# Attention with relative bias plus a gated feed-forward layer on eight cores: shift rows a tick sooner, constant key rows in mid-pair, the projection bias carried by the row of softmax sums

**Profile.** The page is one execution under the profiler, slowest core; times in us unless marked ns, Lnnn a source line. Parts: engine busy times, 40 slices in busy tenths (PEclk is TensorE's granted clock), DMA queues, the critical chain, the costliest instruction groups (busy, mean ns, idle before and its releaser), DMA issues.

```text
span 88.8 us, 3079 instructions; the slowest of 8 cores (87.4 to 88.8 us)
## 1 busy us (share of the span) xinstructions
PE 81.1 (91%) x1264; PEld 48.7 (55%) x1264; DVE 67.4 (76%) x205; ACT 60.2 (68%) x98; POOL 23.4 (26%) x56
## 2 busy tenths in 40 slices
PE   5999899999999899999699999998999899896950
PEld 2425644436535344386355687545768798843940
DVE  4585198998599998989967989995959106997590
ACT  0948772965959999469658879897497972059730
POOL 7903817984961000010010037010010500000000
PEclk9999999999999999999999999999999999999999
DMA  0860197874499658258846346000000000000003
GB/s 21 183 157 10 11 69 200 105 176 100 45 156 251 162 52 141 27 97 180 122 82 52 101 83 65 2 7 6 0 7 0 7 0 0 7 0 0 0 2 116
DMA packets 8876, 6.23 MB, mean 70 GB/s; under 512 B 2813, under 2 KB 8830, under 8 KB 8862
## 3 DMA queue, kind: packets, MB, share of 16 engines
q1 hardware_dynamic: 8526, 5.84, 36.9%
q10 hardware_dynamic: 336, 0.20, 0.7%
HBM read 4.53 MB, written 1.48 MB: 68 GB/s over the span
## 4 chain that ended last, share of the span: by engine, by line
PE 57%; DVE 15%; ACT 11%; issue 10%; DMA 3%; POOL 0%; DVEq 0%
PE ps_max L591 11%; PE ps_exp L651 8%; PE ps_max L552 6%; PE ps_out L709 6%; ACT probs L893 6%; DVE ps_max L1110 5%; PE ps_misc L709 3%; DMA q_stack<-shift_rows 3%; PE ps_exp L568 3%; PE ps_exp L658 3%; PE ps_max L846 2%; PE ps_out L802 2%; PE ps_exp L675 2%; PE ps_exp L562 2%; PE ps_max L746 1%
## 5 line engine op out<-in xcount | busy, mean ns | idle before, releaser
L1110 DVE CUSTOM_DVE_ANT_0 ps_max<-ps_max,bias_tab 128x512 f32<-128x512 f32 x64 | 42.9, 715 | 5.6 <-PE ps_max L591 4.7
L893 ACT ACTIVATE probs<-ps_exp 128x1024 f32<-128x1024 f32 x28 | 28.5, 1023 | 9.7 <-PE ps_exp L658 9.4
L591 PE MATMUL ps_max<-k_stack,q_stack 96*32 96x512 bf16 x256 | 27.7, 384 | 0.7 <-DVE maxes L1110 0.3
L651 PE MATMUL ps_exp<-q_stack,k_stack 116*32 116x512 bf16 x224 | 24.2, 381 | 0.9 <-DMA q_stack<-shift_rows 0.8
L658 PE MATMUL ps_exp<-band_tab,bc_bits 96*32 96x144 bf16 (+2 forms) x224 | 17.4, 240 | 0.0
L709 PE MATMUL ps_out<-probs,v_sb 128*32 128x256 f32 (+1 forms) x176 | 15.3, 399 | 0.0
L591 PEld LDWEIGHTS ps_max<-k_stack,q_stack 96*32 96x32 bf16 x256 | 7.9, 94 | 12.3 <-DVE maxes L1110 7.2
L1297 POOL CAST shift_parts<-maxes 128x8 bf16<-128x8 f32 x8 | 1.5, 189 | 35.5 <-issue 29.2
L658 PEld LDWEIGHTS ps_exp<-band_tab,bc_bits 96*32 96x32 bf16 x224 | 8.7, 98 | 3.0
L651 PEld LDWEIGHTS ps_exp<-q_stack,k_stack 116*32 116x32 bf16 x224 | 8.6, 95 | 2.8 <-DMA q_stack<-shift_rows 1.9
L1110 DVE DVE_READ_ACCUMULATOR2_ANT maxes<- 128x1 f32 x64 | 9.0, 141 | 0.0
(11 more groups left out here) (142 smaller groups left out, 116.5 us busy)
## 6 DMA issues: line engine op xcount, KB each, us to landing
bias_tab<-bias_line_dram SPq DMA_DIRECT2D x8, 128.0 KB, 4.9
k_stack<-k_image SPq DMA_DIRECT2D x6, 96.0 KB, 3.2
q_stack<-q_image SPq DMA_DIRECT2D x12, 48.0 KB, 3.1
band_tab<-band_line_dram SPq DMA_DIRECT2D x6, 60.0 KB, 3.3
band_tab<-band_line_dram SPq DMA_DIRECT2D x3, 120.0 KB, 4.1
q_stack<-qconst SPq DMA_DIRECT2D x2, 144.0 KB
w_sb<-weights SPq DMA_DIRECT2D x2, 128.0 KB, 4.0
y<-y_sb SPq DMA_DIRECT2D x2, 128.0 KB, 1.8
```

Of the source, the lines that this page charges most:

```text
L591: mm = pe.matmul(ps_max[n % 2][c * CHUNK:(c + 1) * CHUNK, :], q_stack[0:MAX_ROWS, 2 * p + a, first:first + CHUNK], k_stack[0:MAX_ROWS, p, ...
L651: pe.matmul(ps_exp[e % 2][c * CHUNK:(c + 1) * CHUNK, a, :], k_stack[0:EXP_ROWS, p, first:first + CHUNK], q_stack[0:EXP_ROWS, 2 * p + a, :] ...
L893: nc.scalar.activation(probs[g % 2][:, p % 2, :, kb, :], ps_exp[e % 2][:, :, :], ACT.Exp).then_inc(exped, 1)
L1110: nc.vector.tensor_tensor_reduce(ps_max[n % 2][:, :], ps_max[n % 2][:, :], window, 1.0, -3.0e38, ALU.add, ALU.max, maxes[p % 2][:, a, qb:q ...
```

**Old kernel.**

| | before |
|---|---|
| median of 3 runs | 90.36 us (90.23 to 92.68) |
| profiled execution: its own time | 90.65 us |
| its span, slowest core (core 7) | 88.8 us (all cores 87.4 to 88.8) |
| mean granted TensorE clock of core 7 | 0.998 |
| PE busy | 81.1 us, 1264 matmuls |
| DVE busy | 67.4 us |
| ACT busy | 60.2 us |
| POOL busy | 23.4 us |

**Reference program.**

```python
def proj(w, b):
    y = jnp.einsum('blc,dc->bld', x, w) + b
    return y.reshape(Bx, Lx, HEADS, HEAD_DIM).transpose(0, 2, 1, 3)
q = proj(wq, bq); k = proj(wk, bk); v = proj(wv, bv)
scores = jnp.einsum('bhqd,bhkd->bhqk', q, k) / np.sqrt(HEAD_DIM)
bias = rel_bias[bucket_ids]                   # by distance query - key, 32 buckets
attn = jax.nn.softmax(scores + bias[None], axis=-1)
out = jnp.einsum('bhqk,bhkd->bhqd', attn, v)
out = out.transpose(0, 2, 1, 3).reshape(Bx, Lx, C)
return jnp.einsum('blc,dc->bld', out, wo) + bo
...
xr = mu_r * x + (1.0 - mu_r) * x_prev         # x_prev: the token before
xk = mu_k * x + (1.0 - mu_k) * x_prev
r = jax.nn.sigmoid(jnp.einsum('btc,dc->btd', xr, W_r))
k_act = jnp.square(jax.nn.relu(jnp.einsum('btc,dc->btd', xk, W_k)))
out = r * jnp.einsum('btc,dc->btd', k_act, W_v)
...
x = x + attention(layernorm(x)); x = x + ffn(layernorm(x))
```

**Patch.**

- `LOADED_LAG` goes: the transpose of shift rows of pairs 2 to 6 stands at tick 8(p+1)+1, behind that tick's exponent scores and ahead of its `p_v`; ACT's copy moves with it and stands ahead of the exponential of that tick.
- ACT writes the constant key rows of pair p at tick 8p+4 (`KEYS_TICK`) instead of 8p.
- The constant of the output projection is made for one row only, the row of sums: `bias_cols` is a 128x32 tile with bv in column 8 and zeros elsewhere, `sums_row` has its one in column 8, so the two matmuls give 32x128 instead of 128x128, zero but for row 8. POOL adds it to the first 32 rows of the last stack of `wo_packed` after the shift split of pair 6; there the normalised sum (which is 1) multiplies it in the projection. `x_acc` goes, DVE adds `x_in`. PE waits for `wo_biased` instead of `wo_loaded`.
- Fillers: 1 instead of 5 after the bias line and 1 between the two halves of the transposes, none at ticks 1 and 10, 12 instead of 10 before the feed-forward layer.
- SP issues each of the three large late loads one pair later. `prepare_ffn_weights` on POOL moves from after pair 5 to after pair 6.
- The norm interleaves the two halves in all steps. In the feed-forward layer ACT runs the first half's relu ahead of the second half's `scale_before`, and DVE takes `k_act` of a half right behind its `z_mixed`.

The diff, cut to its core:

```diff
@@ -103,13 +103,14 @@
-WARM_START, WARM_NORM, WARM_STACKS, WARM_FIRST_TILE, WARM_FFN = 12, 5, 2, 2, 10
+WARM_START, WARM_NORM, WARM_STACKS, WARM_FIRST_TILE, WARM_FFN = 12, 1, 2, 2, 12
 PIECES = ((1, 0, HALF), (1, HALF, LEN), (0, 0, P), (0, P, LEN))
 K_PIECES, FIRST_Q_PIECES = 2, 3
-NORM_SKEW, NORM_ESTIMATED = 1, 4
+NORM_SKEW = 1
+WARM_HALVES = 1
 QUAD = 32
@@ -124,11 +125,12 @@
 TILES = 2 * NB
 MAX_TICKS = PAIRS * TILES
-SHIFT_LAG, LOADED_LAG, EXP_LAG = 2, 3, 6
+SHIFT_LAG, EXP_LAG = 2, 6
 DIRECT_PAIRS = (0, 1, PAIRS - 1)
 FIRST_LOADED = 2
 FIRST_EXPS = (11, 13, 15, 17, 20, 22, 24, 27)
 EXP_UNITS = PAIRS * NB
+KEYS_TICK = 4
 SELECT_TICK, V_TICK, PROJ_BIAS_TICK = 2, 6, 10
@@ -368,7 +369,7 @@
         def shift_pair_at(t):
             for p in range(PAIRS):
-                if t == TILES * (p + 1) - 1 + (SHIFT_LAG if p in DIRECT_PAIRS else LOADED_LAG):
+                if t == TILES * (p + 1) - 1 + SHIFT_LAG:
                     return p
@@ -532,11 +533,11 @@
                     load_tab(p + FIRST_PAIRS)
                 load_shift(p)
-                if p == FIRST_LOADED:
+                if p == FIRST_LOADED + 1:
                     load_band(2)
-                elif p == FIRST_LOADED + 1:
+                elif p == FIRST_LOADED + 2:
                     sp.dma_start(wo_packed[:, :, :], wo_rows).then_inc(wo_loaded, 16)
-                elif p == FIRST_LOADED + 2:
+                elif p == FIRST_LOADED + 3:
                     sp.dma_start(w_sb[:, FR:FV + 1, :], weights[:, FR:FV + 1, :]).then_inc(ffn_loaded, 16)
@@ -738,7 +734,8 @@
                 if blk % HALF_NB == HALF_NB - 1:
                     mm.then_inc(xn_transposed, 1)
+                    if blk < NB - 1:
+                        keep_warm(ps_max[0][:, :], WARM_HALVES)
             pe.wait_ge(wq_scaled, 1)
@@ -794,8 +791,6 @@
                         if part == PARTS - 1:
                             mm.then_inc(selected, 1)
-                if 1 <= t < FIRST_EXPS[0] and t not in SELECT_TICKS and t not in V_TICKS:
-                    keep_warm_chunks(spare_bank)
                 if t in V_TICKS:
@@ -806,15 +801,16 @@
                 if t == PROJ_BIAS_TICK:
                     pe.wait_ge(bias_ready, 1)
-                    pe.matmul(ps_misc[:, 0:DIM], bv_wide[:, :], w_sb[:, WO, :], start=True, stop=False)
-                    pe.matmul(ps_misc[:, 0:DIM], ones_row[:, :], bo_sb[:, :],
+                    pe.matmul(ps_misc[0:QUAD, 0:DIM], bias_cols[:, :], w_sb[:, WO, :], start=True, stop=False)
+                    pe.matmul(ps_misc[0:QUAD, 0:DIM], sums_row[:, :], bo_sb[:, :],
                               start=False, stop=True).then_inc(proj_bias_done, 1)
                 p = shift_pair_at(t)
-                if p is not None and p not in DIRECT_PAIRS:
-                    transpose_shift(p)
                 e = exp_unit_at(t)
                 if exp_unit_at(t - 1) is not None:
                     exp_scores(exp_unit_at(t - 1), 1)
+                if p is not None and p not in DIRECT_PAIRS:
+                    transpose_shift(p)
                 if e is not None:
@@ -825,7 +821,7 @@
             pe.wait_ge(shift_placed, 2 * len(DIRECT_PAIRS))
-            pe.wait_ge(wo_loaded, 16)
+            pe.wait_ge(wo_biased, 1)
             pe.wait_ge(o_normed, 1)
@@ -983,7 +979,7 @@
             act.wait_ge(k_scale_ready, 1)
             for t in range(TICKS):
-                if t % TILES == 0 and t < MAX_TICKS:
+                if t % TILES == KEYS_TICK and t < MAX_TICKS:
                     p = t // TILES
@@ -1014,18 +1010,28 @@
             nc.scalar.preload_act_table_set("exp_and_others")
             act.wait_ge(ffn_weights_ready, 1)
-            for half in range(HALVES):
+            def copy_z(half):
                 act.wait_ge(zn_transposed, half + 1)
                 nc.scalar.activation(z_t[:, half * HALF + 1:(half + 1) * HALF + 1], in_bank(half),
                                      ACT.Copy).then_inc(z_t_ready, 1)
+            def scale_before(half):
                 act.wait_ge(z_t_ready, half + 1)
                 nc.scalar.activation(z_before[:, half * HALF:(half + 1) * HALF], z_t[:, half * HALF:(half + 1) * HALF],
                                      ACT.Copy, scale=mu_less[:, 0:1]).then_inc(z_before_ready, 1)
-            for half in range(HALVES):
+            def relu(half):
                 act.wait_ge(fk_projected, half + 1)
                 nc.scalar.activation(k_relu[:, half * HALF:(half + 1) * HALF], ps_max[half][:, 0:HALF],
                                      ACT.Relu).then_inc(k_relu_ready, 1)
+            copy_z(0)
+            scale_before(0)
+            copy_z(1)
+            relu(0)
+            scale_before(1)
+            relu(1)
             for half in range(HALVES):
@@ -1077,20 +1083,14 @@
                 norm_steps = (lambda half, b: arrive(half), statistics, aggregate, add_epsilon, square,
                               times_less_half, newton_step, scale)
-                def run(half, at):
-                    if at > 1:
-                        dve.wait_ge(norm_chain[half], chained[half])
-                    norm_steps[at](half, slice(half * HALF_NB, (half + 1) * HALF_NB))
-                for n in range(NORM_ESTIMATED + NORM_SKEW):
+                for n in range(len(norm_steps) + NORM_SKEW):
                     for half in range(HALVES):
-                        if 0 <= n - NORM_SKEW * half < NORM_ESTIMATED:
-                            run(half, n - NORM_SKEW * half)
-                for half in range(HALVES):
-                    for at in range(NORM_ESTIMATED, len(norm_steps)):
-                        run(half, at)
+                        at = n - NORM_SKEW * half
+                        if 0 <= at < len(norm_steps):
+                            if at > 1:
+                                dve.wait_ge(norm_chain[half], chained[half])
+                            norm_steps[at](half, slice(half * HALF_NB, (half + 1) * HALF_NB))
             def maximum(n):
@@ -1199,25 +1199,23 @@
                 for step in steps + (multiply_last,):
                     step(half, HALVES, 1 + half)
-            dve.wait_ge(x_acc_ready, 1)
             def add_attention(half):
                 blocks = slice(half * HALF_NB, (half + 1) * HALF_NB)
                 dve.wait_ge(out_projected, half + 1)
-                nc.vector.tensor_tensor(x1[:, blocks, :], proj_banks(half)[:, :, 0:DIM], x_acc[:, blocks, :],
+                nc.vector.tensor_tensor(x1[:, blocks, :], proj_banks(half)[:, :, 0:DIM], x_in[:, blocks, :],
                                         ALU.add).then_inc(x1_ready, 1)
             norm(add_attention, lambda half: dve.wait_ge(x1_ready, half + 1), x1, zn, zn_ready)
             for half in range(HALVES):
                 cols = slice(half * HALF, (half + 1) * HALF)
                 dve.wait_ge(z_before_ready, half + 1)
                 nc.vector.scalar_tensor_tensor(z_mixed[:, cols], z_t[:, half * HALF + 1:(half + 1) * HALF + 1],
                                                col_sb[:, 3:4], z_before[:, cols], ALU.mult, ALU.add
                                                ).then_inc(z_mixed_ready, 1)
-            for half in range(HALVES):
-                cols = slice(half * HALF, (half + 1) * HALF)
                 dve.wait_ge(k_relu_ready, half + 1)
@@ -1274,7 +1274,8 @@
                 nc.gpsimd.memset(v_sb[:, :, GH * g:GH * (g + 1), row:row + 1], 1.0).then_inc(v_filled, 1)
             pool.wait_ge(col_loaded, 16)
-            nc.gpsimd.tensor_copy(bv_wide[:, :], col_sb[:, 2:3].to_broadcast([P, P])).then_inc(bias_ready, 1)
+            link(nc.gpsimd.memset(bias_cols[:, :], 0.0))
+            nc.gpsimd.tensor_copy(bias_cols[:, HD:HD + 1], col_sb[:, 2:3]).then_inc(bias_ready, 1)
             pool.wait_ge(near_copied, 1)
@@ -1302,12 +1303,12 @@
             split_shift(0)
             fill_late(FIRST_HEADS, PAIRS)
-            pool.wait_ge(proj_bias_ready, 1)
-            for half in range(HALVES):
-                pool.wait_ge(x_loaded[half], 16)
-            nc.gpsimd.tensor_tensor(x_acc[:, :, :], x_in[:, :, :],
-                                    proj_bias[:, :].unsqueeze(1).broadcast_to([P, NB, DIM]),
-                                    ALU.add).then_inc(x_acc_ready, 1)
+            def add_projection_bias():
+                pool.wait_ge(wo_loaded, 16)
+                pool.wait_ge(proj_bias_ready, 1)
+                nc.gpsimd.tensor_tensor(wo_packed[0:QUAD, STACKS - 1, :], wo_packed[0:QUAD, STACKS - 1, :],
+                                        proj_bias[:, :], ALU.add).then_inc(wo_biased, 1)
             def multiply_inverse():
@@ -1322,7 +1323,8 @@
             for p in range(1, PAIRS):
                 split_shift(p)
-                if p == 5:
+                if p == 6:
+                    add_projection_bias()
                     prepare_ffn_weights()
```

**Effect.**

| | kernel before | changed kernel |
|---|---|---|
| median over all executions | 90.28 us (10) | 92.28 us (9) |
| lowest to highest | 89.82 to 92.68 | 88.51 to 92.36 |
| profiled execution | 90.65 | 92.31 |
| median span of the cores whose clock stayed up | 87.90 us | 86.10 us |

In the median of all its executions the changed kernel is 2.0 us slower. Of its 12 executions whose cores were recorded, 9 have one or two single cores, not the same ones each time, that finish near 90.5 us with a mean granted clock of 0.962, where undisturbed cores (clock 0.99 or more) finish at 85.3 to 87.7. The kernel waits for its slowest core, so these executions take 92.2 us or more. The text ahead of the prediction has the slowest core as a matter of a few tenths of a microsecond; here it lies 2.8 us or more behind every undisturbed core.

What follows compares the result with a forecast made beforehand. PE was taken to bound the tick loop on average. Gains of 1.35 + 0.4 + 0.05 + 0.2 = 2.0 us took 90.65 to 88.65; 88.5 us was given, with 87.6 to 90.0 to hold 8 in 10.

Steps and rivals of the forecast that it cites:

- Sooner shift rows, net 1.35 us: Tick loop: 1.76 us of PE waits go, less 0.2 for new waits and 0.2 lost to DVE's pace.
- pair 3's 0.8 us: PE's wait for pair 3's shift rows, 0.82 us of empty array, goes because SP issues them 1.3 us sooner.
- the first step of group 2: Tick 59: its wait for a shift copy goes, as the copy is made at tick 57; 0.4 us, bounds 0.25 and 0.61.
- Pair 2's 0.36 us: PE's wait for pair 2's shift rows, 0.36 us of empty array, goes with the issue some 1.2 us sooner.
- the new wait for POOL's parts: Sooner transposes may hold PE up to 0.1 us at each of five pairs; 0.2 us in all, bounds 0 and 0.5.
- Late loads cost nothing: Band table, wo and feed-forward weights moved later cost nothing while slack of 3 us and more is there.
- key rows "even": ACT's exponential waits some 0.3 us for the transpose, before 0.35 us behind key rows: even; key rows stay in mid-pair.
- three signs of being wrong: New `shift_parts` waits over 0.5 us; 512-column fillers or projections after 7 us 0.43 us apart; PE waiting for exponentials.
- Tick 10, 0.4 us: Ahead of tile 11: fillers gone 0.22 us, narrower bias matmuls 0.18; bounds 0.22 and 0.64; the gain is kept.
- the 0.2 at the end: Second norm: interleaved halves let PE go on 0.2 to 0.4 us sooner at the second `zn`; 0.2 us taken.
- The clock, 0.06: Rival: with fewer start fillers TensorE falls to its lower clock, matmuls up to first maxima take twice as long; 91.6 us; chance 0.06.

Runs made afterwards that it cites:

- e7: Kernel before with only the loaded shift rows' transposes one tick sooner, behind the scores: 89.72 us, ratio 0.990.
- e4: Changed kernel with its start fillers back and key rows written at tick 8p again: 89.14 us, ratio 0.986.
- e5: Changed kernel with start fillers back, shift transposes a tick later and key rows at tick 8p again: 90.35 us, ratio 0.995.
- e3: Changed kernel with start fillers back and loaded pairs' shift transposes a tick later, ahead of the scores, again: 89.26 us, ratio 0.987.
- e6: Changed kernel with start fillers back and the band table, wo and feed-forward loads one pair earlier again: 91.54 us.
- e10: As e9, with key rows of pairs 0 to 2 written at ticks 0 to 2: 89.79 us, ratio 0.991.
- e8: Changed kernel with start fillers back and the short fillers of ticks 1 and 10 back too: 89.59 us, ratio 0.989.
- e12: Changed kernel with start fillers back and tick 10's two bias matmuls 128 columns wide again, added columns zero: 89.03 us, one execution.
- e9: Changed kernel with start fillers back and the shift rows' DMA issued by ACT on its own queue: 90.73 us, ratio 1.000.

**Why the prediction was right, and where it was not.**

*The size of the gain held, for the executions in which no core fell.* 2.0 us were predicted; an undisturbed core gained 1.8 (87.90 to 86.10), and the undisturbed executions 88.9 us by their ratio against the 88.5 given. The terms did not all hold.

*Sooner shift rows, net 1.35 us.* The edit alone is 1.11 us (e7). The issue behind the split came 1.2 us sooner, as worked out (1.3), pair 3's 0.8 us (0.75 at tile 39) and the first step of group 2 (0.46 at tile 60 for 0.4) came as predicted. Three steps failed. Pair 2's 0.36 us was not gained: tile 31 came 0.10 us closer, from 0.75 to the 0.65 that DVE needs for a tile, so most of PE's wait there had stood in slack. The price of what follows pair 3 was missed: tile 40 gave 0.19 back. And the new wait for POOL's parts, 0.2 us in the sum, is 0.18 at tile 26 and 0.11 at tile 42 (e7, e4 and e5), 0.3 in all: inside its bounds of 0 and 0.5, but up to 0.1 at a pair was the forecast, and it had left out that at these two ticks the long first step of a group stands behind the transpose. In the change part of tile 26's 0.18 is covered by another cause, since it is still at 1.31 with the transposes late (e3): there, as in the change, the weight load of tick 24's exponent scores waits for an exponential (0.24 us on core 1, 0.26 in the change), which is read from the timelines, and with the key rows at the boundary too it is at 1.20 (e5). (The 49.9 us that the prediction gives for the 64 maxima is 49.7 by 15.03 to 64.74; nothing hangs on it.)

*Late loads cost nothing, key rows "even".* The loads did more than nothing once the rows were late (in e3 and e5 the wait is at tile 47, where the kernel before has it at tile 39), and nothing when they were early (e6). The step on the key rows failed. The prediction looked at pairs 2 and later, where ACT has room. At tick 12 the key rows of pair 1 stand ahead of the first exponentials:

```profile
24.36 0.72 ACT L984 ACTIVATE k_stack<-bc_bits,k_scale 20x512 bf16<-20x512 bf16 x1
25.10 1.94 ACT L889 ACTIVATE probs<-ps_exp 128x1024 f32<-128x1024 f32 x2
```
```profile
26.18 0.40 PE L647 MATMUL ps_exp<-q_stack,k_stack 116*32 116x512 bf16 x4 [0.21 <-ACT probs L889]
```

PE waits for an exponential, and tile 16 is 0.18 us later. The key rows at another tick take that away (e4, e10), and so does anything that makes tile 11 late (e8, e12), so it is a bound that shows only once tick 10 is quick.

All three signs of being wrong that the prediction had named are there: waits for `shift_parts` of 0.6 us where 0.5 was the limit, waits for exponentials (though the kernel before has some too), and on the fallen core projections that take 1.85 us for 1.10.

*Tick 10, 0.4 us.* The term was mis-sized at tile 11: 0.71, above the bound of 0.64 (tile 11 even left DVE without idle time). The fillers are 0.21, as said; the narrow matmuls are 0.49 and not 0.18, because the load is not only shorter but, by the timelines, no longer stands behind its 0.27 us of "issue". That the gain "is kept" failed: in the loop 0.5 is left of it, since tile 16 gave 0.18 back. That the whole sum came out is partly luck: this term was too small and the shift rows' too large.

*Start and end.* No gain was predicted in the start and none was measured. For the 0.2 at the end 0.29 was measured, 0.17 of it the norm; the second `zn` came 0.40 us closer to the first (0.3 predicted).

*The clock, 0.06.* This is the step that failed. The rival had 6 in 100, and its mechanism came true in 9 of 12 executions, at 92.3 us (91.6 was its price), on single cores. The loss on such a core is 3.7 us or more of late first tile, above the 3 us of the rival, and it outweighs the whole gain. The prediction argued against it from the stretch of 80.3 to 82 us at the end, in which the clock stayed up, and which it read as idle for over half of its time. The reading is wrong: PE is busy for 0.96 of these 1.70 us, and for 1.24 of the 1.30 us right ahead of them (core 7, kernel before):

```profile
79.00:80.30 1.30, 1.24 (x6) 0.44 (x4) 1.09 (x8) 1.13 (x4) 0.00 (x0) 1.00 0.00 0
80.30:82.00 1.70, 0.96 (x5) 0.63 (x6) 1.33 (x7) 1.66 (x3) 0.00 (x0) 1.00 0.00 0
```

So that stretch was not as idle as was thought, it had other work ahead of it, and it said nothing on the start; the kernel before had no stretch with the start's fillers missing, so no row could give a chance as low as 6 in 100. The prediction also treated the fall as one for all cores together: that single cores fall, a different one each time, and that the slowest of eight decides, was left out of its chances. By the runs, dropping the fillers won 0.05 us or less on an undisturbed core and cost 3.7 on a fallen one. The Trainium skill (TensorE: Matmul & The Clock Gate, What's actually happening) says that the throttled clock is the default and activity releases it. The trace agrees: the first 12 fillers stand 0.43 us apart and the later ones 0.22, and core 7 fell back to a granted clock of 0.5 behind 0.61 us without a matmul.

*What stays open:* why one core falls and another with the same sequence, earlier or later, does not; and why the rows of one core land in 2 us and those of another in 5.

**What to carry to other kernels.**

A filler is priced by what the clock does without it, not by the time it takes: take it out alone, and read the granted clock of every core over several executions, because the slowest core decides and it is a different one each time. Two edits that mend the same lateness must be undone together to see what they are worth (1.38 us here, against 0.58 and -0.14 one by one). Here the wait for a small transfer stood one transfer further on once a large load had been moved behind it, and the earlier issue removed it on most cores; single cores still wait up to 2 us. An instruction moved forward in an engine's queue makes everything behind it wait for its inputs too (0.19 us at tick 25).

**What was not expected of the hardware.**

- Cores in one execution, 0.44 and 0.49 us apart in the same sequence of matmuls, were granted different clocks: 0.5 from 9 to about 16 us on core 7, 1.0 throughout on the later core 1 and on the earlier core 2. The fall is not settled by the program alone.
- A DMA of 4 KB was used between 1.8 and 5.4 us after its issue, on different cores and pairs (1.8 and 4.0 us on one core in e5, 4.9 in e8, 5.4 in e9). A queue of its own did not help (2.3 us of waiting in e9), so it is not the order in SP's queue alone.
- A wait in mid-kernel, 2.34 us by the weight load and 2.04 us of empty array, was followed by a granted clock of 0.50 (41 to 43 us, e9, core 7). The core ended 2.6 us behind core 2, whose wait of 2.1 us was followed by no fall.
- A weight load of 128 columns in float32 stood behind 0.27 us of "issue", which the load of 32 columns did not: 0.31 us on the path from a difference that the earlier trace rows prices at 0.09 a load.
